# Two convolutions with a temporal depthwise stage: the first convolution of two units as seven block products

**Profiler page.** How to read it: one execution, slowest core, us unless ns; L and a number is a source line. 1 busy time by engine, 2 the same in 40 slices (tenths; PEclk the granted TensorE clock), 3 DMA queues, 4 the chain that set the end, 5 groups by cost and what they waited for, 6 DMA issues and landing times.

```text
span 2152.1 us, 23257 instructions
## 1 busy us (share of the span) xinstructions
PE 2137.3 (99%) x9408; PEld 1768.4 (82%) x9408; DVE 1349.7 (63%) x2168; ACT 454.1 (21%) x605; POOL 12.1 (1%) x14
## 2 busy tenths in 40 slices
PE   7999999999999999999999999999999999999999
PEld 6888888888888888888888888888888888888887
DVE  6766556655666566656665566556665666566654
ACT  4312221122112221212122212221122212221210
POOL 2000000000000000000000000000000000000000
PEclk9999999999999999999999999999999999999999
DMA  8647758495685948858497474965868468674723
GB/s 197 119 97 93 118 83 93 97 95 107 89 97 99 107 86 93 101 107 89 94 91 124 79 96 95 91 110 91 95 103 103 89 93 105 101 89 93 98 40 79
DMA packets 1066939, 211.31 MB, mean 98 GB/s; under 512 B 1065296, under 2 KB 1065296, under 8 KB 1066832
## 3 DMA queue, kind: packets, MB, share of 16 engines
q1 hardware_dynamic: 1066688, 209.78, 66.9%
q10 hardware_dynamic: 144, 0.05, 0.0%
HBM read 107.00 MB, written 102.76 MB: 97 GB/s over the span
## 4 chain that ended last, share of the span: by engine, by line
PE 98%; DVE 1%; ACT 0%; DMA 0%; issue 0%; SPq 0%; ACTq 0%
PE o_ps L229 17%; PE o_ps L230 17%; PE o_ps L228 17%; PE y_ps L189 16%; PE y_ps L190 16%; PE y_ps L191 16%; DVE yd L353 0%; DVE yd L343 0%; DMA xs<-x_dram 0%; DVE x_lo L334 0%; ACT yd L273 0%; DVE d_lo L359 0%; ACT x_hi L264 0%; DVE xs L365 0%; DVE x_lo L329 0%
## 5 line engine op out<-in xcount | busy, mean ns | idle before, releaser
L353 DVE SCALAR_TENSOR_TENSOR yd<-yd,params 128x448 f32<-128x448 f32 (+2 forms) x1176 | 654.8, 611 | 0.0
L189 PE MATMUL y_ps<-x_hi,w_hi 128*128 128x512 f32 x1568 | 611.9, 390 | 11.0 <-DVE x_lo L329 6.8
L190 PE MATMUL y_ps<-x_lo,w_hi 128*128 128x512 f32 x1568 | 611.7, 390 | 0.0
L191 PE MATMUL y_ps<-x_hi,w_lo 128*128 128x512 f32 x1568 | 611.4, 390 | 0.0
L228 PE MATMUL o_ps<-d_hi,w_hi 128*128 128x512 f32 x1536 | 597.5, 389 | 0.0
L229 PE MATMUL o_ps<-d_lo,w_hi 128*128 128x512 f32 x1536 | 597.5, 389 | 0.0
L230 PE MATMUL o_ps<-d_hi,w_lo 128*128 128x512 f32 x1536 | 597.5, 389 | 0.0
L334 DVE TENSOR_TENSOR x_lo<-xs,x_hi 128x1024 fp32r<-128x1024 f32 x192 | 234.6, 1223 | 548.0 <-ACT x_hi L264 548.0
L365 DVE SCALAR_TENSOR_TENSOR xs<-o_ps,params,xs 128x512 f32<-128x512 f32 x392 | 291.9, 745 | 118.3 <-PE o_ps L230 118.3
L189 PEld LDWEIGHTS y_ps<-x_hi,w_hi 128*128 128x128 f32 x1568 | 295.3, 188 | 73.3 <-DVE x_lo L329 6.7
L191 PEld LDWEIGHTS y_ps<-x_hi,w_lo 128*128 128x128 f32 x1568 | 295.3, 188 | 61.4
(11 more groups left out here) (21 smaller groups left out, 74.4 us busy)
## 6 DMA issues: line engine op xcount, KB each, us to landing
xs<-x_dram SPq DMA_DIRECT2D x272, 256.0 KB, 5.3
out_dram<-xs SPq DMA_DIRECT2D x272, 256.0 KB, 4.4
xs<-x_dram SPq DMA_DIRECT2D x16, 240.0 KB, 4.1
out_dram<-xs SPq DMA_DIRECT2D x16, 240.0 KB, 5.5
xs<-x_dram SPq DMA_DIRECT2D x16, 224.0 KB, 4.3
out_dram<-xs SPq DMA_DIRECT2D x16, 224.0 KB, 5.7
xs<-x_dram SPq DMA_DIRECT2D x16, 208.0 KB, 4.1
out_dram<-xs SPq DMA_DIRECT2D x16, 208.0 KB, 5.9
```

Source lines behind the costliest of these rows:

```text
L189: nc.tensor.matmul(y, hi, x_hi[:, k, :], start=(k == 0), stop=False)
L190: nc.tensor.matmul(y, hi, x_lo[:, k, :], start=False, stop=False)
L191: last = nc.tensor.matmul(y, lo, x_hi[:, k, :], start=False, stop=(k == KB - 1))
L353: nc.vector.scalar_tensor_tensor(d, yd[:, i, of], taps[:, i, tap:tap + 1], d, ALU.mult, ALU.add).then_inc(tap_done, 1)
```

**Old kernel.**

| what | before |
|---|---|
| time, median of 3 runs (lowest to highest) | 2153.97 us (2153.0 to 2154.69) |
| the profiled execution: time, span | 2154.01 us, 2152.1 us |
| PE busy, matmuls | 2137.3 us (99%), 9408 |
| PEld busy | 1768.4 us (82%) |
| DVE busy, instructions | 1349.7 us (63%), 2168 |
| ACT busy, instructions | 454.1 us (21%), 605 |
| POOL busy | 12.1 us (1%) |
| share of PE in the chain that ended last | 98% |
| granted clock of TensorE | 0.999 |
| moved by DMA | 211.31 MB, mean 98 GB/s |

**Task.**

```python
y = jnp.einsum('nchw,oc->nohw', x, w1[:, :, 0, 0]) + b1[None, :, None, None]
z = y.reshape(B, T, IC, H, W).transpose(0, 3, 4, 2, 1).reshape(B * H * W, IC, T, 1)
out = _dwconv_t(z, wb1, bb1) + _dwconv_t(z, wb2, bb2) + _dwconv_t(z, wb3, bb3) + _dwconv_t(z, wb4, bb4)
out = out.reshape(B, H, W, IC, T).transpose(0, 4, 3, 1, 2).reshape(BT, IC, H, W)
out = jnp.einsum('nihw,oi->nohw', out, w2[:, :, 0, 0]) + b2[None, :, None, None]
return x + out
```

**Modification.** Units 1 to 48 are taken in 24 pairs, unit 0 alone. For a pair, conv1 is a product of a 2 x 2 matrix of weight blocks (halves of the output and input channels) and a 2 x 2 matrix of blocks of x (halves of the input channels, the two units). It is written as seven products of blocks instead of eight, with four sums of weight blocks S1 to S4, made once, and four sums of x blocks T1 to T4, made for each pair by VectorE and split like x. Each product has 2 x 4 x 3 = 24 matmuls. Products are added in two sets of PSUM banks, and y of each quarter is put together from a copy of one set (ScalarE) and an add of the other (VectorE). The centre tap moves from VectorE to ScalarE. The split x and the split d share two operand slots `q_hi`, `q_lo`, used in turn. Unit 0 runs four products of 24 matmuls with the same weights. The diff, cut to its core (`side` is one tap for two blocks, `add_y..` the adds for y, `split_x` and `split_t` the split of half an operand, `split_d` of one block of d):

```diff
+    PAIRS = (UNITS - 1) // 2
+    KH, MH = KB // 2, MB // 2
+    PRODUCTS = 7
+    A11_B11, A12_B21, S3_T3, S2_T2, A22_T4, S1_T1, S4_B22 = range(PRODUCTS)
...
+    def operand_of(p, i):
+        at = {A11_B11: 0, A12_B21: 1, S3_T3: 3, S2_T2: 5, A22_T4: 6, S1_T1: 7, S4_B22: 8}[i]
+        return first_of(p) + at + (1 if p == 0 and at < 4 else 0)
+    def operand_of_d(u):
+        if u == 0:
+            return first_of(0) + 3
+        p = (u + 1) // 2
+        if p == PAIRS:
+            return first_of(p) + (0 if u % 2 else 1)
+        return first_of(p) + (2 if u % 2 else 4)
...
+        Y_OF = {D11: Y_A, D21: Y_B, D22: Y_A, D12: Y_C}
+        M_OF = {D11: 0, D21: MH, D22: MH, D12: 0}
...
+        used = {0: (product_done, 2 * MH), 1: (product_done, 3 * MH), 2: (product_done, 4 * MH)}
+        for p in range(PAIRS):
+            for i in range(PRODUCTS):
+                used[operand_of(p, i)] = (product_done, MH * (product_of(p, i) + 1))
+        for u in range(UNITS):
+            used[operand_of_d(u)] = (o_done, KB * (u + 1))
...
+            pool.wait_ge(s_ready[1], 1)
+            nc.gpsimd.tensor_tensor(S3, A11, A21, ALU.subtract).then_inc(s_ready[3], 1)
+            nc.gpsimd.tensor_tensor(S2, S1, A11, ALU.subtract).then_inc(s_ready[2], 1)
+            split_sum(S3_T3, S3)
+            split_sum(S2_T2, S2)
+            pool.wait_ge(wc_lo_ready[A12_B21], 2)
+            pool.wait_ge(s_ready[2], 1)
+            nc.gpsimd.tensor_tensor(S4, A12, S2, ALU.subtract).then_inc(s_ready[4], 1)
+            split_sum(S4_B22, S4)
...
+            def product(i, n, g, banks, free=None, freed=0, starts=True, first=False):
+                adds = not starts
+                for c in range(MH):
+                    if free is not None:
+                        pe.wait_ge(free, freed + c + 1)
+                    for k in range(KH):
+                        if c == 0 and k % 2 == 0:
+                            pe.wait_ge(b_lo_ready, 2 * g + k // 2 + 1)
+                            if first:
+                                halved = i in (A11_B11, A12_B21)
+                                pe.wait_ge(wc_lo_ready[i], k // 2 + 1 if halved else 1)
+                        hi, lo = wc_hi[:, i, k, c, :], wc_lo[:, i, k, c, :]
+                        qh, ql = q_hi[:, n % 2, k, :], q_lo[:, n % 2, k, :]
+                        o = banks[c][:, 0:COLS]
+                        nc.tensor.matmul(o, hi, qh, start=(k == 0 and starts), stop=False, skip_group_check=adds)
+                        nc.tensor.matmul(o, hi, ql, start=False, stop=False, skip_group_check=adds)
+                        last = nc.tensor.matmul(o, lo, qh, start=False, stop=(k == KH - 1), skip_group_check=adds)
+                    last.then_inc(product_done, 1)
...
-            conv1(0)
-            for u in range(UNITS - 2):
-                conv1(u + 1)
-                conv2(u)
-            conv1_last(UNITS - 1)
-            conv2(UNITS - 2)
-            conv2(UNITS - 1, d_hi=last_hi, d_lo=last_lo)
+            product(A11_B11, 0, 0, w_ps, first=True)
+            product(S1_T1, 0, 0, z_ps, first=True)
+            product(A12_B21, 1, 1, w_ps, starts=False, first=True)
+            product(A22_T4, 2, 2, z_ps, starts=False, first=True)
+            for p in range(PAIRS):
+                def of_pair(i, banks, free, freed, **more):
+                    product(i, operand_of(p, i), b_of(p, i), banks, free, freed, **more)
+                if p == 0:
+                    of_pair(A11_B11, z_ps, first_y, MH)
+                    of_pair(A12_B21, w_ps, first_y, 0)
+                    conv2(0)
+                else:
+                    of_pair(A11_B11, z_ps, y12_begun, MH * (p - 1))
+                    of_pair(A12_B21, w_ps, y12_done, MH * (p - 1))
+                    conv2(a(p - 1))
+                of_pair(S3_T3, w_ps, y11_done, MH * p, first=(p == 0))
+                if p > 0:
+                    conv2(b(p - 1))
+                of_pair(S2_T2, z_ps, y11_begun, MH * p, starts=False, first=(p == 0))
+                of_pair(A22_T4, w_ps, y22_begun, MH * p, starts=False)
+                of_pair(S1_T1, z_ps, y21_begun, MH * p, starts=False)
+                of_pair(S4_B22, w_ps, y21_done, MH * p, first=(p == 0))
+            conv2(a(PAIRS - 1))
+            conv2(b(PAIRS - 1))
...
+            def split_b(n, h, raw):
+                if n >= 2:
+                    act.wait_ge(*used[n - 2])
+                nc.scalar.activation(q_hi[:, n % 2, half(h), :], raw, ACT.Copy).then_inc(b_hi_ready, 1)
+            def split_x(n, u, kh, h):
+                act.wait_ge(x_loaded[u % RING][(KB // 4) * kh + h], 16 * moved(u))
+                split_b(n, h, x_half(u, kh, h))
+            def split_t(p, i, h):
+                act.wait_ge(t_ready, 2 + 8 * p + 2 * (i - S3_T3) + h + 1)
+                split_b(operand_of(p, i), h, yd[:, T_AT[h], :, :])
...
+            for p in range(PAIRS):
+                split_x(operand_of(p, A12_B21), a(p), 1, 0)
+                split_x(operand_of(p, A12_B21), a(p), 1, 1)
+                if p > 0:
+                    center_of(p - 1, D12, 0, y12_done)
+                    center_of(p - 1, D12, 1, y12_done)
+                for m in range(MB):
+                    split_d(a(p - 1) if p > 0 else 0, m)
+                if p == 0:
+                    split_sum(S3_T3, S3, 3)
+                    split_sum(S2_T2, S2, 2)
+                begin_y11(p, 0)
+                begin_y11(p, 1)
+                center_of(p, D11, 0, y11_done)
+                center_of(p, D11, 1, y11_done)
+                split_t(p, S3_T3, 0)
+                split_t(p, S3_T3, 1)
...
+                if p > 0:
+                    for m in range(MB):
+                        split_d(b(p - 1), m)
+                split_t(p, S2_T2, 0)
+                split_t(p, S2_T2, 1)
+                begin_y22(p, 0)
+                begin_y22(p, 1)
+                split_t(p, A22_T4, 0)
+                split_t(p, A22_T4, 1)
+                split_t(p, S1_T1, 0)
+                begin_y21(p, 0)
+                split_t(p, S1_T1, 1)
+                begin_y21(p, 1)
+                split_x(operand_of(p, S4_B22), b(p), 1, 0)
+                split_x(operand_of(p, S4_B22), b(p), 1, 1)
+                center_of(p, D21, 0, y21_done)
+                center_of(p, D21, 1, y21_done)
+                if p < PAIRS - 1:
+                    split_x(operand_of(p + 1, A11_B11), a(p + 1), 0, 0)
+                    split_x(operand_of(p + 1, A11_B11), a(p + 1), 0, 1)
+                begin_y12(p, 0)
+                begin_y12(p, 1)
+                center_of(p, D22, 0, y22_done)
+                center_of(p, D22, 1, y22_done)
...
+            def split_t(p, i, h):
+                split_b(operand_of(p, i), b_of(p, i), h, yd[:, T_AT[h], :, :])
+            def sum_t(p, i, h):
+                b11, b21 = x_half(a(p), 0, h), x_half(a(p), 1, h)
+                b12, b22 = x_half(b(p), 0, h), x_half(b(p), 1, h)
+                t = yd[:, T_AT[h], :, :]
+                if i == S3_T3:
+                    dve.wait_ge(x_loaded[b(p) % RING][h], 16 * moved(b(p)))
+                    dve.wait_ge(x_loaded[b(p) % RING][KB // 4 + h], 16 * moved(b(p)))
+                    if h == 0:
+                        dve.wait_ge(d_lo_ready, MB * (a(p - 1) + 1 if p > 0 else 1))
+                    elif p > 0:
+                        dve.wait_ge(sides_done[D12], SIDES * turn(D12, p))
+                else:
+                    dve.wait_ge(b_lo_ready, 2 * (b_of(p, i) - 1) + h + 1)
+                left, right, op = {S3_T3: (b22, b12, ALU.subtract), S2_T2: (t, b11, ALU.add),
+                                   A22_T4: (t, b21, ALU.subtract), S1_T1: (b12, b11, ALU.subtract)}[i]
+                nc.vector.tensor_tensor(t, left, right, op).then_inc(t_ready, 1)
...
+            def add_y(p, y, c, i, bank, begun, done):
+                dve.wait_ge(product_done, MH * product_of(p, i) + c + 1)
+                dve.wait_ge(begun, MH * p + c + 1)
+                nc.vector.tensor_tensor(yd[:, y, c, :], bank[c][:, 0:COLS], yd[:, y, c, :], ALU.add).then_inc(done, 1)
+            def add_y11(p, c):
+                add_y(p, Y_A, c, A12_B21, w_ps, y11_begun, y11_done)
+            def add_y21(p, c):
+                add_y(p, Y_B, c, A22_T4, w_ps, y21_begun, y21_done)
+            def add_y22(p, c):
+                add_y(p, Y_A, c, S1_T1, z_ps, y22_begun, y22_done)
+            def add_y12(p, c):
+                add_y(p, Y_C, c, S4_B22, w_ps, y12_begun, y12_done)
+            def side(p, q, n):
+                tap = SIDE_TAPS[n]
+                shift = (tap - MID) * SPAN
+                to = slice(max(0, -shift), COLS - max(0, shift))
+                of = slice(max(0, shift), COLS - max(0, -shift))
+                for c in range(MH):
+                    if n == 0:
+                        dve.wait_ge(center_done[q], MH * turn(q, p) + c + 1)
+                    else:
```

(279 more changed lines are left out.)

315 lines of the change are left out of this document (135 added, 180 removed).

**After the run.**

| what | before | after |
|---|---|---|
| time, median (lowest to highest, runs) | 2154.23 us (2153.0 to 2154.69, 4) | 2081.24 us (2080.37 to 2083.06, 4) |
| the profiled execution: time, span | 2154.01, 2152.1 us | 2080.37, 2078.2 us |
| matmuls, PE busy | 9408, 2137.3 us | 8832, 2020.4 us |
| DVE busy | 1349.7 us (63%) | 1769.3 us (85%) |
| ACT busy | 454.1 us (21%) | 735.8 us (35%) |

A forecast was written before the change was run, and what follows sets the result against it. Bound by TensorE's matmuls: 2001.3 us for 8832, plus 20.3 existing start and end, 7 pauses, 10 longer start, 8 end = 2046.6 us span; about 2 more by the runs' clock. Predicted 2048 us, 8 in 10 between 2030 and 2090.

The forecast's parts named there:

- TensorE's matmuls set the time: Mid-kernel TensorE never pauses; 576 matmuls fewer, all on the path, at 0.2266 us each save 130.5 us.
- VectorE holds the added work: Per pair of units, VectorE's added work takes about 70 us against 81.6 us of TensorE: it fits, at 85%.
- The strongest case against: VectorE's fixed order stops TensorE over 4.7 us in each pair; gain gone, about 2165 us; slower given 0.05.
- The allowance for that place: Second half of S3_T3's operand arrives about when wanted in each pair; 0.3 us a pair allowed, 7 us.
- The start: Kernel's start gets longer, through unit 0's waits and fewer products ahead of conv2(0); estimated at 10 us.
- sums in series: In the start, unit 0 waits for four sums and remainders in series; part of the 10 us.
- a shorter cover for conv2 of unit 0: In the start, conv2(0) has 10.9 us of products ahead instead of 21.8; part of the 10 us.
- The end: At the kernel's end nothing covers the last taps and splits of d: 8 us.

**Why the prediction was right, and which of its terms were off.**

The direction, the main cause and the range were right: forecast were 2048 us and 2030 to 2090, measured 2081.24. The centre was 33 us too low, and the range held only because it was wide on that side: 42 us above the centre, 18 below.

**TensorE's matmuls set the time: right.** The forecast took 576 matmuls at the spacing of 0.2266 us off the path, 130.5 us; 73.9 us of them arrived in the span. With 552 matmuls put back and the rest of the change kept, the kernel took 2173.14 us in one run, 92 us more than the change and 19 us more than the kernel before. So the matmuls that are gone are the main cause of the gain, shown on the chip.

**VectorE holds the added work: right.** Forecast were about 70 us of work in the 81.6 us of a pair of units, 85%; the page after says 85%. The strongest case against, that VectorE's order stops TensorE for over 4.7 us in each pair and eats the gain, did not occur: behind the start VectorE stops TensorE at one place in each pair, for 1.39 us.

**The allowance for that place was mis-sized: this is the term that failed.** The forecast named the right product, S3_T3 (weight sum S3 by x sum T3), and the right half of its operand, put its arrival "about when it is wanted" and allowed 0.3 us a pair. It measured 1.39 us a pair, 32 us in all instead of 7. In the pair looked at, VectorE's remainder of that half was ready at 1066.13 us and wanted at 1064.97. That is 1.2 us late at the end of some 33 us in which VectorE never waits, 3 to 4%, and with no slack allowed for, all of it became a pause, in every pair. It is a matter of order and not of load: with nothing left out, but two output adds moved from ahead of that half's sum to behind it, and a third and one tap from ahead of its remainder to behind it, the pause vanished, a pair took 81.60 us and the kernel 2045.42 us.

**The start was mis-sized too: 10 us forecast, 20.8 measured.** Two causes were counted, sums in series and a shorter cover for conv2 of unit 0. A third was left out: GpSimd makes weight sums and remainders at the same time, and it and VectorE slowed each other. Two remainders took 6.67 us beside GpSimd's sums and 2.35 us without them, TensorE paused for 6.17 us, and the clock granted to it in the window from 40 to 60 us was 0.67. With GpSimd's instructions on whole tiles in the start cut to 8 columns the kernel took 2066.22 us, 15.0 us less, and 7.2 of the 20.8 us were left. How much of the 15.0 the kernel before lost too, to its own GpSimd work, is not shown, so the 20.8 us are not split exactly between GpSimd and the two causes that were counted. One loss falls under neither GpSimd nor the two causes as they were put: the first pair has no conv2 between its third and its fourth product, and TensorE paused for 3.05 us ahead of the fourth, until 0.11 us after VectorE's remainder for it ended; with GpSimd's work cut it still paused for 2.43 us. The kernel before shows the collision already: two centre taps took 5.17 us at 33.96 us beside two remainders of GpSimd, and 0.99 us at 48.06 us.

**The end: 8 us forecast, 3.8 left by subtraction.** The last taps and splits of d (the sum of taps that conv2 reads) are indeed uncovered, but they stop TensorE only twice, for 1.56 and 1.53 us.

Together: 2046.6 us of span forecast, 25.0 more for the pauses, 10.8 more for the start and 4.2 less for the end make the 2078.2 us of the trace.

**What to carry to other kernels.**

In this kernel, bound by matmuls, trading one product in eight of conv1 for additions paid, since the additions fitted beside the matmuls on other engines; what decided the rest was the order of the busy engine's queue at one hand-over, not its share of busy time, which was 85% with the pause and 86% without it. An instruction that another engine is about to wait for belongs ahead of those whose reader comes later (here output adds whose banks are next needed a whole product later); if a walk through the queue shows a hand-over with no slack, count a few per cent of the queue's length as a pause in every round (3 to 4% here, one case). Work given to GpSimd in a stretch where TensorE waits for VectorE is not free.

**What the runs showed of the hardware that was not expected.**

GpSimd and VectorE slowed each other about as if they ran in turns: 3.34 us each for a remainder on VectorE (1.18 us alone) and an instruction of GpSimd (2.40 us alone), both of 1024 columns. Taps, which read two tensors, showed it as well: six took 6.70 us beside remainders on GpSimd and 3.64 us with GpSimd's work cut. The kernel before shows it for an instruction with one tensor; GpSimd's row and then VectorE's from its trace, the centre taps beside GpSimd and without it:

```profile
33.81 5.03 POOL L181 TENSOR_TENSOR w_lo<-xs,w_hi 128x1024 fp32r<-128x1024 f32 x2 [8.08 <-ACT w_hi L253]
```

```profile
33.96 5.17 DVE L343 TENSOR_SCALAR yd<-yd,params,bias 128x512 f32<-128x512 f32 x2
...
48.06 0.99 DVE L343 TENSOR_SCALAR yd<-yd,params,bias 128x512 f32<-128x512 f32 x2
```

Not every instruction of VectorE was slowed. An output add, which reads PSUM and one tensor in SBUF, kept its 0.75 us inside an instruction of GpSimd that kept its 2.40 us (from the trace of the change):

```profile
65.47 2.40 POOL L263 TENSOR_TENSOR wc_lo<-yd,wc_hi 128x1024 fp32r<-128x1024 f32 x1
```

```profile
65.89 0.75 DVE L618 SCALAR_TENSOR_TENSOR xs<-o_ps,params,xs 128x512 f32<-128x512 f32 x1 [2.74 <-PE o_ps L318]
```

The long pauses of TensorE in the start cost more than their length. Behind the pause of 6.17 us in the change most of the first twelve matmuls stood 0.43 us apart and not 0.23, the lower of the two levels (1.2 and 2.4 GHz). The window from 40 to 60 us, in the change and with GpSimd's work cut, where the pauses in the same place were 1.11 and 1.66 us (the clock is the third number from the end):

```profile
40.00:60.00 20.00, 12.86 (x36) 9.51 (x37) 20.00 (x22) 3.85 (x6) 9.33 (x4) 0.67 0.61 105
```

```profile
40.00:60.00 20.00, 18.34 (x80) 14.64 (x80) 14.84 (x25) 7.76 (x11) 1.54 (x5) 1.00 0.61 105
```

The pauses of 1.05 us in each pair left the granted clock at 1.00.
